# A graph network kernel: the count of the attention's edges by target moves from the second aggregation to the attention stage

## The edit

The one-hot matrices and their matmuls leave `aggregate_edges` and go into `attend`. There VectorE writes a `hot` for 6 columns in each of the first 171 of 196 steps, ahead of taking the step's results, and TensorE multiplies it one step later. The running sum over the counts, which stood ahead of the steps, now stands behind them. The targets are loaded once more in `attention_table`, and the four operations that split them into fields move there from `pack_attention`. The second aggregation gets its eighth PSUM bank back.

```diff
 def pack_attention(nc, k, w, a):
-                link(nc.vector.tensor_scalar(wide[:, :], high[:, 0:GCH], 7, None, ALU.logical_shift_right))
-                link(nc.vector.tensor_copy(tally.fields[:, :, 0], wide[:, :]))
-                link(nc.vector.tensor_scalar(wide[:, :], high[:, 0:GCH], P - 1, None, ALU.bitwise_and))
-                link(nc.vector.tensor_copy(tally.fields[:, :, 1], wide[:, :]))
...
 def aggregate_edges(nc, k, table, q, agg, begun, w, first, last, clear, words=None):
-        NB = BANKS - 1 if tally else BANKS
+        NB = BANKS
-            COLS = 5
...
                 for g in range(groups):
                     add(g)
                     sort_on_vector(nc, dve, w, share(g), share(g + 1), sort_ps)
-                    if tally and g < tallies:
-                        if g >= 2:
-                            dve.wait_ge(tallied, g - 1)
-                        n, at = len(cols(g)), cols(g)[0]
-                        nc.vector.tensor_tensor(hot[:, g % 2, 0:n, :, :], bc(bc(k.iota[:, :], 2, 1), n, 1), bc(tally.fields[:, at:at + n, :], P, 3),
-                                                ALU.is_equal).then_inc(hot_done, 1)
...
-                        if tally and 1 <= g <= tallies:
-                            pe.wait_ge(hot_done, g)
-                            for c in cols(g - 1):
-                                h = hot[:, (g - 1) % 2, c % COLS, :, :]
-                                ins = nc.tensor.matmul(count_ps[0:TILES, 0:P], h[:, 0, 0:TILES], h[:, 1, :], start=c == 0, stop=c == GCH - 1)
-                            ins.then_inc(tallied, 1)
...
 def attention_table(nc, k, a, heads, table, sorted_words, words, src, dst, fields):
+                sp.dma_start(goal[:, :], a["gdst"].rearrange("r e -> (r e)").rearrange("(p n) -> p n", p=P)).then_inc(goal_in, 16)
...
+                dve.wait_ge(goal_in, 16)
+                link(nc.vector.tensor_scalar(wide[:, :], goal[:, :], 7, None, ALU.logical_shift_right))
+                link(nc.vector.tensor_copy(fields[:, :, 0], wide[:, :]))
+                link(nc.vector.tensor_scalar(wide[:, :], goal[:, :], P - 1, None, ALU.bitwise_and))
+                link(nc.vector.tensor_copy(fields[:, :, 1], wide[:, :]))
...
 def attend(nc, k, a, table, words, src, dst, fields, res, nodes, f, ys):
+        COLS = 6
+        TALLIES = -(-GCH // COLS)
...
+                def tally(g):
+                    pe.wait_ge(hot_done, g + 1)
+                    for c in cols(g):
+                        h = hot[:, g % 2, c % COLS, :, :]
+                        ins = nc.tensor.matmul(count_ps[0:TILES, 0:P], h[:, 0, 0:TILES], h[:, 1, :], start=c == 0, stop=c == GCH - 1)
+                    ins.then_inc(tallied, 1)
...
                     results(n)
+                    if 1 <= n <= TALLIES:
+                        tally(n - 1)
...
                     next(pieces, None)
+                    if n < TALLIES:
+                        if n >= 2:
+                            dve.wait_ge(tallied, n - 1)
+                        c, at = len(cols(n)), cols(n)[0]
+                        v.tensor_tensor(hot[:, n % 2, 0:c, :, :], bc(bc(k.iota[:, :], 2, 1), c, 1), bc(fields[:, at:at + c, :], P, 3),
+                                        ALU.is_equal).then_inc(hot_done, 1)
                     take(n)
+
+                dve.wait_ge(tallied, TALLIES)
+                link(v.tensor_copy(counts[0:TILES, :], count_ps[0:TILES, 0:P]))
+                link(v.tensor_scalar(ends[0:TILES, :], counts[0:TILES, :], 1.0, None, ALU.add))
...
                 for _ in pieces:
                     pass
```

More of the change, by code:

```diff
@@ L42 @@
 Pairs = namedtuple("Pairs", "row place weight tile")
-Tally = namedtuple("Tally", "fields counts words")
 class Kept:
@@ L558, in records_stored, with pack_attention @@
     sp.wait_ge(r.stored, 16)
-def pack_attention(nc, k, w, a, tally):
+def pack_attention(nc, k, w, a):
     with Stage(nc) as s:
-        wide = s.sb("wide", [P, GCH], I32)
         packed, filled, chain = s.sem("packed"), s.sem("filled"), s.sem("chain")
@@ L661, in _, with aggregate_edges @@
                         nc.tensor.transpose(turned[b % 2][:, f, :], asf[:, b % 2, f, :], k.ident[:, :]).then_inc(transposed, 1)
-def aggregate_edges(nc, k, table, q, agg, begun, w, first, last, clear, tally=None):
+def aggregate_edges(nc, k, table, q, agg, begun, w, first, last, clear, words=None):
     groups = EPAIRS // BANKS
@@ L675, in aggregate_edges @@
         spread = s.sb("spread", [P, 2 * BANKS, P], F32)
-        NB = BANKS - 1 if tally else BANKS
+        NB = BANKS
         part = s.ps("part", [P, NB, 512])
-        if tally:
-            COLS = 5
[L680 to L683, removed]
+        worded = s.sem("worded")
         sort_ps = [part[:, h, :] for h in range(2)]
@@ L713, in _ @@
                         sp.dma_start(pieces[j], bc(k.zero[:, 0:pieces[j].shape[-1]], pieces[j].shape[1], 1)).then_inc(cleared[j % 2], 16)
-                if tally:
+                if words is not None:
                     sp.wait_ge(w.chain, w.links[-1])
-                    sp.dma_start(tally.words.rearrange("(p n) -> p n", p=P), w.key[w.swaps[-1] % 2][:, :].bitcast(I32)).then_inc(worded, 16)
+                    sp.dma_start(words.rearrange("(p n) -> p n", p=P), w.key[w.swaps[-1] % 2][:, :].bitcast(I32)).then_inc(worded, 16)
                     sp.wait_ge(worded, 16)
@@ L752, in _ @@
                     sort_on_vector(nc, dve, w, share(g), share(g + 1), sort_ps)
-                    if tally and g < tallies:
-                        if g >= 2:
-                            dve.wait_ge(tallied, g - 1)
-                        n, at = len(cols(g)), cols(g)[0]
-                        nc.vector.tensor_tensor(hot[:, g % 2, 0:n, :, :], bc(bc(k.iota[:, :], 2, 1), n, 1), bc(tally.fields[:, at:at + n, :], P, 3),
-                                                ALU.is_equal).then_inc(hot_done, 1)
-                if tally:
-                    dve.wait_ge(tallied, tallies)
-                    nc.vector.tensor_copy(tally.counts[0:TILES, :], count_ps[0:TILES, 0:P]).then_inc(ready, 1)
             @block.tensor
@@ L1552, with attention_table @@
 GROWS = HEADS * GEXP + 2 * HEADS
-def attention_table(nc, k, a, heads, table, sorted_words, words, src, dst):
+def attention_table(nc, k, a, heads, table, sorted_words, words, src, dst, fields):
     W = HEADS * GEXP
@@ L1561, in attention_table @@
         mine, prod = s.sb("mine", [P, TILES, GROWS], F32), s.sb("prod", [P, TILES, W], F32)
-        loaded, words_in, chain, made, stored = (s.sem(n) for n in ("loaded", "words_in", "chain", "made", "stored"))
+        goal, wide = s.sb("goal", [P, GCH], I32), s.sb("wide", [P, GCH], I32)
+        loaded, words_in, goal_in, chain, made, stored = (s.sem(n) for n in ("loaded", "words_in", "goal_in", "chain", "made", "stored"))
         with nc.Block() as block:
@@ L1585, in _, with attend @@
                 link(nc.vector.tensor_scalar(dst[:, :], words[:, 0:1], 15, FIELD, ALU.logical_shift_right, ALU.bitwise_and))
-def attend(nc, k, a, table, words, src, dst, counts, res, nodes, f, ys):
+                dve.wait_ge(goal_in, 16)
[3 more added lines that the diff above has]
+                link(nc.vector.tensor_copy(fields[:, :, 1], wide[:, :]))
+def attend(nc, k, a, table, words, src, dst, fields, res, nodes, f, ys):
     W, S, B = HEADS * GEXP, HEADS * GEXP + HEADS, GWIDE
@@ L1620, in attend @@
         row, both, fixed = s.sb("row", [P, GROWS], F32), s.sb("both", [P, 3, S], F32), s.sb("fixed", [P, GROWS], F32)
-        small_ps = s.ps("small_ps", [P, 512])
+        counts = s.sb("counts", [P, P], F32)
+        COLS = 6
+        TALLIES = -(-GCH // COLS)
+        cols = lambda g: range(g * COLS, min((g + 1) * COLS, GCH))
+        hot = s.sb("hot", [P, 2, COLS, 2, P], BF16)
+        hot_done, tallied = s.sem("hot_done"), s.sem("tallied")
+        small_ps, count_ps = s.ps("small_ps", [P, 512]), s.ps("count_ps", [P, 512])
         last_ps, base_ps = small_ps[:, 0:TILES], small_ps[:, TILES:TILES + 1]
@@ L1749, in _ @@
                     results(n)
+                    if 1 <= n <= TALLIES:
+                        tally(n - 1)
+                pe.wait_ge(run, 1)
+                nc.tensor.matmul(base_ps[0:TILES, :], k.before[0:TILES, 0:TILES], ends[0:TILES, P - 1:P], start=True, stop=True).then_inc(based, 1)
+                pe.wait_ge(ended, 1)
+                nc.tensor.transpose(last_ps, ends[0:TILES, :], k.ident[0:TILES, 0:TILES]).then_inc(turned, 1)
                 pe.wait_ge(tail_done, 1)
@@ L1816, in _ @@
                 link(v.tensor_copy(spot_i[:, :], spot[:, :]))
[L1818 to L1826, removed]
                 link(v.memset(power[:, 0, :, 0:1], 0.0))
@@ L1884, in _ @@
                     next(pieces, None)
-                    take(n)
+                    if n < TALLIES:
[4 more added lines that the diff above has]
+                                        ALU.is_equal).then_inc(hot_done, 1)
+                    take(n)
```

(24 more changed lines are left out.)

## What the kernel has to compute

```python
# second aggregation: gather a row for each edge, scale it, sum by target
h = x_ln @ W
agg = segment_sum(edge_weight[:, None] * h[col], row, 12500)
x = x + relu(batch_norm(agg + bias))
# attention: softmax over the edges of each target, then the best 2 of 4 experts
h = (x_flat @ W_gat).reshape(M, HEADS, NUM_EXPERTS)      # 4 heads x 4 experts
e = leaky_relu(a_src[src] + a_dst[dst])
ee = exp(e - segment_max(e, dst)[dst])
agg = segment_sum(h[src] * (ee / segment_sum(ee, dst)[dst])[:, :, None], dst)
scores = layer_norm(agg + b_gat).mean over heads
w, picked = softmax(top_k(scores, 2))
out = sum over experts e of gate[e] * (gelu(x @ W1[e] + b1[e]) @ W2[e] + b2[e])
```

## The kernel as it stood

| what | before |
|---|---|
| median of 3 runs | 8430.36 us (8428.58 to 8435.77) |
| the profiled execution's own time | 8428.52 us |
| its span in the trace | 8426.7 us |
| granted TensorE clock, mean of the span | 0.816 |
| busy PE / DVE / ACT / POOL | 5581.3 / 4913.1 / 3701.0 / 5070.4 us |
| attention stage, PE busy with the experts' matmuls (L1728, L1738) | 714.7 + 709.4 us |
| idle time of POOL ahead of its gathers, second aggregation (L728) / attention (L1652) | 477.4 / 341.9 us, all of it "issue" |
| first gather to last gather, first aggregation | 271.1 to 2310.8 us |
| first gather to last gather, second aggregation | 4159.4 to 6300.3 us |
| first gather to last gather, attention | 6615.9 to 8045.0 us |

### Its profile

How to read it: one execution, slowest core, us unless ns; L and a number is a source line. 1 busy time by engine, 2 the same in 40 slices (tenths; PEclk the granted TensorE clock), 3 DMA queues, 4 the chain that set the end, 5 groups by cost and what they waited for, 6 DMA issues and landing times. The chain is left out here.

```text
span 8426.7 us, 93763 instructions
## 1 busy us (share of the span) xinstructions
PE 5581.3 (66%) x21802; PEld 4400.1 (52%) x21802; DVE 4913.1 (58%) x8896; ACT 3701.0 (44%) x9714; POOL 5070.4 (60%) x4775
## 2 busy tenths in 40 slices
PE   5455555555567999964455555555556799999917
PEld 4244444444455666643344444444445688888805
DVE  5355555555577999717666767666767333322215
ACT  3466666666631222213356655555552233333303
POOL 2677777777732222114377777777774577777750
PEclk8777777777758999987677878787876799999958
DMA  4333444333332111125333333333333422222219
GB/s 142 92 113 111 115 113 114 112 103 102 99 106 68 35 40 50 40 60 158 111 97 97 98 96 97 96 96 97 96 99 124 120 66 68 66 68 65 64 39 345
DMA packets 533829, 817.62 MB, mean 97 GB/s; under 512 B 120035, under 2 KB 404824, under 8 KB 532984
## 3 DMA queue, kind: packets, MB, share of 16 engines
q0 software_dynamic: 200736, 454.79, 20.2%
q1 hardware_dynamic: 332572, 356.83, 13.2%
HBM read 606.33 MB, written 206.47 MB: 96 GB/s over the span
## 5 line engine op out<-in xcount | busy, mean ns | idle before, releaser
L775 PE MATMUL part<-rows,spread 128*128 x6656 | 2255.9, 512 | 1817.4 <-SPq L707 1671.3
L775 PEld LDWEIGHTS part<-rows,spread 128*128 128x128 f32 x6656 | 1728.2, 266 | 2292.4 <-issue 1937.5
L745 DVE TENSOR_TENSOR agg<-agg,part 128x256 f32 x3328 | 1400.3, 421 | 1517.6 <-PE part L775 1146.5
L728 POOL DMA_INDIRECT rows<-h,row x1568 | 1664.5, 1062 | 506.3 <-issue 477.4
L728 POOL DMA_INDIRECT rows<-f,row x1568 | 1563.3, 997 | 505.5 <-issue 477.3
L800 ACT ACTIVATE spread<-iota,place 128x128 f32<-128x128 f32 x3328 | 1017.1, 388 | 1751.5 <-PE part L775 1569.9
L1652 POOL DMA_INDIRECT rows<-gat,src x1122 | 1088.5, 970 | 341.9 <-issue 341.9
L806 ACT ACTIVATE spread<-spread,weight 128x128 f32<-128x128 f32 x3328 | 1017.6, 388 | 13.7
L1728 PE MATMUL hid_ps<-ft,w 128*128 128x256 f32 x3136 | 714.7, 381 | 18.4 <-ACT hid L1779 9.4
L1738 PE MATMUL y_ps<-w,hid 128*128 128x256 f32 x3136 | 709.4, 379 | 0.0
L512 POOL COPY spare<-pay 128x1024 f32<-128x1024 f32 x105 | 222.4, 2118 | 727.8 <-DVE pay L499 505.4
(11 more groups left out here) (374 smaller groups left out, 6205.3 us busy)
## 6 DMA issues: line engine op xcount, KB each, us to landing
x<-x SPq DMA_DIRECT2D x56, 896.0 KB, 9.2
expert_rows<-y SPq DMA_DIRECT2D x196, 256.0 KB
made<-expert_rows SPq DMA_DIRECT2D x14, 3584.0 KB
rows<-f,row POOLq DMA_INDIRECT x1568, 2.8
rows<-h,row POOLq DMA_INDIRECT x1568, 2.8
rows<-gat,src POOLq DMA_INDIRECT x1122
xbuf<-zero SPq DMA_DIRECT2D x128, 128.0 KB
x<-xbuf SPq DMA_DIRECT2D x32, 512.0 KB
```

The lines of the kernel that those rows point to most:

```text
L728: pool.indirect_dma_start(out=rows[:, u, :], out_offset=None, in_=table, in_offset=bass.IndirectOffsetOnAxis(ap=q.row[:, c:c + 1], axis=0) ...
L745: nc.vector.tensor_tensor(sum_t, sum_t, part[:, p % NB, 0:D], ALU.add).then_inc(added, 1)
L775: nc.tensor.matmul(part[:, p % NB, 0:D], spread[:, p % (2 * BANKS), :], row_p, start=True, stop=True).then_inc(multiplied, 1)
```

## Expected

The prediction took GpSimd's issue of gathers to bound both stages. From 8430 us it subtracted 75 and 4 and added 188, about 8539 us; it predicted 8538 us, range 8470 to 8605.

## Measured

The edit cost 1.1% of the run time.

The changed kernel takes 8529.93 us (median of 6 runs, 8522.07 to 8535.74) against 8434.25 us of the kernel before beside it: a ratio of 1.0111, 95% interval 1.0098 to 1.0124. It is slower by about 96 us. The profiled execution took 8526.89 us with a span of 8525.2 us; the span of before was 8426.7 us.

The account below looks back on a forecast made before the run.

Parts of the forecast that it names:

- What bounds the stages: Second aggregation and attention: GpSimd's issue of gathers bounds both; the aggregation's only idle time is 0.30 us of issue per gather.
- How a gather is held: A gather meeting a wide VectorE operation on SBUF data is held until it ends: 1.91 or 2.04 us against 0.95.
- The removed part: Second aggregation: the 205 builds take about 75 us of the gathers' 175 us excess with them when they leave.
- The four operations that split the targets into fields: The splits leave their old place, saving some 4 us, and come back before the attention, mostly beside a transfer.
- The added part: Attention: 171 builds of 1.79 us each hold a gather by about 1.1 us, 188 us, all on the path.
- TensorE stays within the longer gathers: Attention: TensorE, with 1424 us of expert matmuls and under 90 us of counts, stays within the longer gathers.
- The strongest way to the other side: Builds cost the aggregation 150 us but hold attention gathers only 0.5 us each, 85 us: 8365 us; faster by over 0.2%: 0.07.

## Review

### Why the prediction was right

The main cause, shown by the runs: each one-hot build on VectorE, a comparison of two operands in SBUF, holds the gather that GpSimd issues beside it until the build ends, and the gathers set the length of both stages. Moved, the builds cost the attention 166.2 us of gather time and spared the second aggregation 70.8 us. With the builds of the changed kernel cut to one element and every matmul kept, the attention's gathers fell from 1254.7 to 1084.3 us busy and the kernel from 8530 to 8403 us (from a ratio of 1.0111 to 0.9955 to the kernel before). With the same builds at the same length, but one operand read from PSUM, the gathers took 1082.8 us and the kernel 8404 us.

Point by point:

- **What bounds the stages.** The prediction said that GpSimd's issue of gathers bounds both. It does: GpSimd's idle time ahead of the attention's gathers was 341.9 us before and after, 0.30 us each, all issue. In the second aggregation it was 477.4 us of issue in both, and one wait of 28.9 us ahead of the first gather. With five sixths of TensorE's counting matmuls taken away the kernel still took 8524 us.
- **How a gather is held.** The prediction read from two instances that a wide VectorE operation on SBUF data holds a gather until it ends. Of the builds this holds throughout: 204 of 205 in the kernel before and all 171 in the changed one held one gather each, which ended 0.81 to 0.83 us behind its build. Gathers were also held by the multiplication of the gathered rows that each of the attention's 33 blocks has; those ended 0.73 to 0.74 us behind it.
- **The removed part, forecast 75 us.** Measured 70.8 us. The kernel before with its builds cut to one element, and its banks and matmuls unchanged, took 8368 us against 8436 us, with gathers of 1594.8 us in place of 1664.5.
- **The four operations that split the targets into fields, forecast to save 4 us: not shown.** They take 2.9 us together in the trace. The stretch from the first aggregation's last gather to the second's first was 4.0 us shorter in the profiled run of the changed kernel (1844.6 us), but in four variants of it, with the operations moved as well, it took 1847.4 to 1849.3 us, against 1848.6 and 1849.5 us in the two kernels that have them in their old place. That the difference equals the forecast is chance.
- **The added part, forecast 188 us: the term that was sized too high.** It measured 166.2 us. Every build did hold a gather, as forecast, but on average for 0.95 us in place of 1.1 us: 162.5 us in all. The single holds run from 0.15 to 1.57 us, since a gather that starts late in a build is held only for the rest of it. The other 3.7 us lie with the stage's other operations. The 1.1 us were scaled by length from 0.86 us for each of the attention's 33 multiplications, to which the prediction gave the stage's whole excess of 28 us before; by the trace 31 of them held a gather, for 25 us. A hold depends on the moment at which gather and operation meet, and not on the operation's length alone.
- **TensorE stays within the longer gathers.** So it was: the last gather started at 8140.7 us and the experts' last matmul at 8122.7 us, with a granted clock of 0.97 against 0.98 before. But the room was small: with the builds cut to one element, the experts' last matmul started at 8016 us and the last gather at 7978 us, and the kernel stopped at 8403 us, not at the 8364 us that the gathers alone would give.
- **The strongest way to the other side,** builds that hardly hold a gather in the attention (0.5 us each, 8365 us), didn't happen: 0.95 us each.

The sum came to 8539 us and the kernel took 8529.93 us. The miss of 9 us is smaller than that of its largest term, and that is luck: the 22 us too much on the added part are partly offset by 4 us too much on the removed part, by the 4 us that the four operations were to save, which no run shows, and by the kernel before, which took 8434 us beside the changed one and not 8430.

Why the same work costs more in its new place is seen in the timelines. In the second aggregation most builds (170 of 205) stood right behind the sort's minimum and maximum. This is the kernel before:

```profile
5008.86 1.22 DVE L493 TENSOR_TENSOR key<-key 128x1024 f32<-128x1024 f32 x1
5009.15 1.76 POOL L728 DMA_INDIRECT rows<-h,row  x1 [0.30 <-issue]
5010.12 1.23 DVE L494 TENSOR_TENSOR key<-key 128x1024 f32<-128x1024 f32 x1
5011.20 0.95 POOL L728 DMA_INDIRECT rows<-h,row  x1 [0.30 <-issue]
5011.38 1.49 DVE L757 TENSOR_TENSOR hot<-iota,fields 128x1280 bf16<-128x1280 f32 x1
5012.46 1.23 POOL L728 DMA_INDIRECT rows<-h,row  x1 [0.31 <-issue]
```

The sort had already held one gather (1.76 us). Set free, the gathers follow each other every 1.25 us, about the length of a sort operation, so one slips in just ahead of the build at 5011.20, and the next meets only its last part and takes 1.23 us. That is the rule there: of the 204 held gathers, 150 started 1.08 to 1.10 us after their build, which lasts 1.49 us. The holds come to 69.6 us, within 1.2 us of what the change gave back. In the attention most builds have no such operation ahead of them, and the gathers' starts are spread over the build. So the move paid 0.95 us for each of 171 builds to save 0.34 us for each of 205. That the sort sets this rhythm is read from the trace; no run took the sort away from the builds.

### What to carry to other kernels

Where GpSimd issues indirect DMAs back to back, count VectorE's operations with two SBUF operands beside them as time on the path, each up to about its own length, however idle VectorE is (a cast with one SBUF operand held a gather here too, 1.17 us in place of 0.94): a place where VectorE waits most of the time (860 us of the attention's experts here) is not free. Before such work is moved, see whether one operand can be read from PSUM, or whether the operation can be cut, since a gather slips in between two operations: here the one turned a loss of 96 us into a gain of about 38 us (8404 against 8443 us) and the other into one of about 10 us (8433 against 8443 us), with the same result computed. And a hold depends on what stands ahead of the operation, so the rate of the old place isn't the rate of the new one.

### What the runs showed of the hardware

- Cutting an operation helps even though it lengthens VectorE's work: 342 builds of 956 ns (313.0 us) made the gathers 66 us longer than builds with one operand in PSUM did (1149.1 against 1082.8 us), where 171 of 1755 ns (300.0 us) made them 172 us longer (1254.7 against 1082.8).
- With one operand in PSUM the builds held no gather at all (none that started inside one took more than 0.96 us), and that operand costs VectorE nothing: 1751 ns for a build, against 1755 ns with both in SBUF.
- Beside a build a gather is held or not by where it starts. In the kernel before and the changed one together, the 15 gathers that started within 0.043 us after a build did were not held; of the 376 that started 0.054 us or more after, 375 were, and the one that wasn't started 0.14 us ahead of the build's end. A held gather ends 0.82 us behind the operation and an undisturbed one takes 0.94 us, so the point at which it is held lies about 0.12 us after its start; that is an estimate from these two numbers.
